# Turning the second norm's tiles with VectorE's block transposes and SBUF transfers in a state-space and feed-forward kernel

## The diff under test

In the first seven batches TensorE's transposes `T` are gone. VectorE turns each 32x32 block of a normed tile in place of them (`turn`) into `x2q`, which holds one pair of tiles. When both tiles of a pair are turned, SyncE's queue carries them with four SBUF to SBUF transfers of 128 KB, one for each group of 32 partitions, back into the pair's columns of `work`, so that each block's columns lie on 128 partitions. They are begun between that queue's loads and stores. ScalarE takes the high part from there, and GpSimd, no longer VectorE, the low part. The rows come out in another order, which a permuted copy of `Ws1` made on the host answers; the last batch keeps TensorE's transposes and permutes in `x1_norm`. The orders of all engines in `tail` and `body` are rewritten.

```diff
+        x2q = sb("x2q", [P, 4, 2 * P])
+        def wait_moved(eng, b, j):
+            eng.wait_ge(moved, 4 * 16 * (b * MS + j // 2 + 1))
+        def pair_of(i):
+            return work[:, 2 * i:2 * i + 2, :].rearrange("p s d -> p (s d)")
+        def moved_tile(j):
+            return pair_of(j // 2).rearrange("p (a s k i) -> p s a k i", a=4, s=2, k=KD)[:, j % 2, :, :, :]
+        def by_blocks(xT):
+            return xT.rearrange("p k (a i) -> p a k i", a=4)
...
             def one_pass(b, rep):          # SyncE
...
+                    if rep + 1 < NB:
+                        move(b, 2 * m)
                     if rep + 2 < NB:
                         load_next_x(b + 2, m)
+                    if rep + 1 < NB:
+                        move(b, 2 * m + 1)
                     eng.wait_ge(S["x1_ok"], body_at("x1_ok", b, m * MS + MS - 1))
                     eng.dma_start(x1_v[b][:, js, :], xres[:, js, :]).then_inc(S[f"x1_st{m}"], 16)
...
+            def move(b, i):                # SyncE
+                eng.wait_ge(S["turned"], body_at("turned", b, 2 * i + 1))
+                for a in range(4):
+                    eng.dma_start(pair_of(i)[:, a * 2 * P:(a + 1) * 2 * P], x2q[32 * a:32 * a + 32, :, :])
+                        .then_inc(moved, 16)
...
             def body(b, rep):              # TensorE
...
                 G(*a, 7)
-                T(*a, 0)
-                T(*a, 1)
                 Y(*a, 4)
                 H(*a, 0, 0)
+                H(*a, 0, 1)
                 Y(*a, 5)
-                H(*a, 0, 1)
                 B(*a, 0)
-                T(*a, 2)
-                T(*a, 3)
                 SG(*a, 0)
                 Y(*a, 6)
                 W1f(*a, 0, 0)
...
                 W2(*a, 2)
-                T(*a, 4)
-                T(*a, 5)
                 H(*a, 1, 0)
                 H(*a, 1, 1)
                 B(*a, 1)
+                SG(*a, 1)
                 W2(*a, 3)
-                T(*a, 6)
-                T(*a, 7)
-                SG(*a, 1)
...
             def tail(b, rep):              # TensorE; {k: scan step behind the k-th three matmuls}
-                G(*a, 0, {2: 0})
-                scan_step(*a, 1)
-                W1f(*a, 1, 0, {2: 2})
+                G(*a, 0, {0: 0, 1: 1, 2: 2})
+                W1f(*a, 1, 0)
...
             def body(b, rep):              # ScalarE
...
                 sig(*a, 0, 1)
-                hs(*a, 6)
                 x1_norm(*a, 3)
-                t_hi(*a, 2)
-                s_gate(*a, 0)
-                t_hi(*a, 3)
+                t_hi(*a, 1)
+                gate(*a, 7)
+                hs(*a, 6)
                 hs(*a, 7)
                 ones_in(*a, 1)
                 ft_hi(*a, 4)
+                t_hi(*a, 2)
+                t_hi(*a, 3)
                 ft_hi(*a, 5)
+                s_gate(*a, 0)
...
+            def turn(b, rep, j):           # VectorE
+                eng.wait_ge(S["xn2_ok"], body_at("xn2_ok", b, j))
+                if j % 2 == 0 and (b or j):
+                    wait_moved(eng, *divmod(b * L + j - 2, L))
+                eng.transpose(out=x2q[:, :, (j % 2) * P:(j % 2 + 1) * P].rearrange("p q (k i) -> p q k i", k=KD),
+                              in_=work[:, j, :].rearrange("p (k q r) -> p q k r", q=4, k=KD)).then_inc(S["turned"], 1)
...
+            def t_low(b, j):               # GpSimd
+                eng.wait_ge(S["t_hi"], body_at("t_hi", b, j))
+                eng.tensor_tensor(by_blocks(x2T_lo[:, j % MS, :, :]), moved_tile(j),
+                                  by_blocks(x2T_hi[:, j % MS, :, :]).bitcast(F32), ALU.subtract).then_inc(S["t_lo"], 1)
...
             def body(b):                   # GpSimd
...
                 h1_low(b + 1, 1, 1)
                 outs(b, 0)
+                t_low(b, 4)
+                t_low(b, 5)
+                t_low(b, 6)
+                t_low(b, 7)
+                z_rs(b, 2)
                 outs(b, 1)
```

More of the change, by code:

```diff
@@ L16, with build @@
 ROUTE_GAP = 16.5
-def build(nc, x, xt, A, AT, BwT, Bb, CwT, Cb, DwT, Db, s1T, s1b, s2T, s2b, gwT, gb, Ws1, Ws2, W1, W2, Wr, eye, out):
+def build(nc, x, xt, A, AT, BwT, Bb, CwT, Cb, DwT, Db, s1T, s1b, s2T, s2b, gwT, gb, Ws1p, Ws1, Ws2, W1, W2, Wr, eye, out):
     NB, T, D = x.shape
@@ L115, in build @@
                     gate_ok=L, hs_hi_ok=L, t_hi=L, relu_ok=NM * KF, sq_ok=NM * KF, zn_ok=L,
-                    scan_ok=15, hs_lo_ok=L, v_ok=L, v_var=L, vn_ok=L, x1_var=L, xn2_ok=L, t_lo=L, h2hi_ok=NM * KF,
+                    scan_ok=15, hs_lo_ok=L, v_ok=L, v_var=L, vn_ok=L, x1_var=L, xn2_ok=L, t_lo=L, h2hi_ok=NM * KF, turned=L,
                     z_var=L, z_nm=L,
@@ L131, in build @@
         x_first = sem("x_first")
+        moved = sem("pair_moved")
         zero_ok = sem("zero_ok")
@@ L237, in build @@
         FM_RING = (2, ["w10", "w11", "h00", "h01", "b0", "s0", "w00", "w01", "h10", "h11", "b1", "s1"])
-        TR_RING = (2, ["t0", "t1", "t2", "t3", "t4", "t5", "t6", "t7"])
         HF_RING = (2, ["w10", "w11", "h00", "h01", "w00", "w01", "h10", "h11"])
-        for size, order in (TM_RING, FM_RING, TR_RING, HF_RING):
+        for size, order in (TM_RING, FM_RING, HF_RING):
             assert len(order) % size == 0
@@ L272, in tr_bank @@
         def tr_bank(name):
-            return TR[slot(TR_RING, name)]
+            return TR[int(name[1]) % len(TR)]
         def hf_row(name):
@@ L290, in build @@
         FM_FREED = {"w": "sq_ok", "h": "h1_ok", "b": "u_ok", "s": "s_ok"}
-        TR_FREED = {"t": "t_lo"}
         HF_FREED = {"w": "h2lo_ok", "h": "h1lo_ok"}
@@ L375, in _ @@
             load("c", CwT, D)
-            load("f1", tiles(Ws1), FH)
+            load("f1", tiles(Ws1p), FH)
             load("f2", tiles(Ws2), D)
@@ L401, in norm_rows @@
                    .then_inc(S[f"rows_ld{m}"], 16)
+            def move(b, i):
+                eng.wait_ge(S["turned"], body_at("turned", b, 2 * i + 1))
+                for a in range(4):
+                    eng.dma_start(pair_of(i)[:, a * 2 * P:(a + 1) * 2 * P], x2q[32 * a:32 * a + 32, :, :])                       .then_inc(moved, 16)
             def one_pass(b, rep):
@@ L553, in T @@
             def T(b, rep, j):
-                wait_free(eng, TR_RING, f"t{j}", b, rep, TR_FREED)
+                if j >= len(TR):
+                    eng.wait_ge(S["t_lo"], body_at("t_lo", b, j - len(TR)))
                 eng.wait_ge(S["xn2_ok"], body_at("xn2_ok", b, j))
@@ L668, in tail @@
                 a = (b, rep)
-                G(*a, 0, {2: 0})
-                scan_step(*a, 1)
-                W1f(*a, 1, 0, {2: 2})
+                G(*a, 0, {0: 0, 1: 1, 2: 2})
+                W1f(*a, 1, 0)
                 scan_step(*a, 3)
[L673 to L676, removed]
+                W1f(*a, 1, 1, {0: 4})
+                G(*a, 1, {0: 5, 1: 6})
+                scan_step(*a, 7)
+                G(*a, 2, {1: 8, 2: 9})
+                scan_step(*a, 10)
+                W2(*a, 4)
+                scan_step(*a, 11)
+                W2(*a, 5)
                 scan_step(*a, 12)
-                W2(*a, 4)
-                W2(*a, 5)
-                G(*a, 3, {1: 13, 2: 14})
+                G(*a, 3, {2: 13})
                 W2(*a, 6)
+                scan_step(*a, 14)
                 W2(*a, 7)
@@ L885, in t_hi @@
             def t_hi(b, rep, j):
-                eng.wait_ge(S["t_done"], body_at("t_done", b, j))
+                if rep == NB - 1:
+                    eng.wait_ge(S["t_done"], j + 1)
+                else:
+                    wait_moved(eng, b, j)
                 if j == 0 and rep > 0:
@@ L891, in t_hi @@
                     eng.wait_ge(S["w1_done"], body_at("w1_done", b, KF * (j // MS) - 1))
-                eng.activation(x2T_hi[:, j % MS, :, :], tr_bank(f"t{j}")[:, :].rearrange("p (k n) -> p k n", n=P),
-                               ACT.Copy).then_inc(S["t_hi"], 1)
+                if rep == NB - 1:
+                    eng.activation(x2T_hi[:, j % MS, :, :], tr_bank(f"t{j}")[:, :].rearrange("p (k n) -> p k n", n=P),
+                                   ACT.Copy).then_inc(S["t_hi"], 1)
+                else:
+                    eng.activation(by_blocks(x2T_hi[:, j % MS, :, :]), moved_tile(j), ACT.Copy).then_inc(S["t_hi"], 1)
             def x1_norm(b, rep, j):
                 eng.wait_ge(S["x1_nm"], body_at("x1_nm", b, j))
-                eng.activation(work[:, j, :], xres[:, j, :], ACT.Identity, bias=nmx[:, j:j + 1], scale=rsx[:, j:j + 1])\
+                dst, src = work[:, j, :], xres[:, j, :]
+                if rep == NB - 1:
+                    dst = dst.rearrange("p (k r q) -> p k q r", k=KD, q=4)
+                    src = src.rearrange("p (k q r) -> p k q r", k=KD, q=4)
+                eng.activation(dst, src, ACT.Identity, bias=nmx[:, j:j + 1], scale=rsx[:, j:j + 1])\
                    .then_inc(S["xn2_ok"], 1)
@@ L972, in tail @@
                 hidden(*a, 1, 0)
+                gate(*a, 0)
                 hidden(*a, 1, 1)
                 hs(*a, 0)
```

(201 more changed lines are left out.)

## The computation

```python
# x: (8, 1024, 512) float32
def attn(x):                       # 128 states
    s = sigmoid(silu(x @ s_w1.T + s_b1) @ s_w2.T + s_b2)
    u = (x @ B_w.T + B_b) * s
    h_t = h_(t-1) @ A.T + u_t      # a scan over 1024 steps
    y = h @ C_w.T + C_b + x @ D_w.T + D_b
    return y * sigmoid(x @ g_w.T + g_b)

def ffn(x):                        # hidden width 256; 8 experts, whose weights are truncated to whole numbers
    return square(relu(x @ Ws1)) @ Ws2 + routed(x)

x = x + layernorm(attn(layernorm(x)))
x = x + layernorm(ffn(layernorm(x)))
```

## Baseline

| what | us |
|---|---|
| median of 3 runs | 836.48 (836.48 to 836.67) |
| the profiled execution's own time | 836.82 |
| its span | 835.0 |
| TensorE busy, whole span | 811.4 (97%) |
| VectorE busy | 620.4 (74%) |
| ScalarE busy | 344.3 (41%) |
| GpSimd busy | 400.7 (48%) |
| from 300 to 400 us, busy: TensorE, VectorE, ScalarE, GpSimd | 99.71, 77.04, 42.11, 50.02 |
| share of the DMA engines from 300 to 400 us | 0.32 |

### Profiler output for the unedited kernel

The page is one execution under the profiler, slowest core; times in us unless marked ns, Lnnn a source line. Parts: engine busy times, 40 slices in busy tenths (PEclk is TensorE's granted clock), DMA queues, the critical chain, the costliest instruction groups (busy, mean ns, idle before and its releaser), DMA issues. The chain is left out here.

```text
span 835.0 us, 11106 instructions
## 1 busy us (share of the span) xinstructions
PE 811.4 (97%) x3868; PEld 670.4 (80%) x3868; DVE 620.4 (74%) x1393; ACT 344.3 (41%) x555; POOL 400.7 (48%) x504
## 2 busy tenths in 40 slices
PE   7989999999999999999999999999999999999995
PEld 6778878887888878888788887888788887888873
DVE  7867886788858786678866888678976778744674
ACT  4524344353434444244543434444434344432343
POOL 1243545545435446264472554544644545624455
PEclk9999999999999999999999999999999999999998
DMA  8423214332225212362034421434222411122112
GB/s 286 168 99 155 101 51 151 113 141 102 100 102 192 111 52 102 111 243 101 0 127 163 165 102 50 148 105 152 101 102 101 174 79 51 51 102 102 50 51 102
DMA packets 23486, 95.18 MB, mean 114 GB/s; under 512 B 5123, under 2 KB 7555, under 8 KB 15622
## 3 DMA queue, kind: packets, MB, share of 16 engines
q1 hardware_dynamic: 22998, 94.27, 31.1%
q10 hardware_dynamic: 432, 0.20, 0.1%
HBM read 60.84 MB, written 33.61 MB: 113 GB/s over the span
## 5 line engine op out<-in xcount | busy, mean ns | idle before, releaser
L1899 POOL TENSOR_TENSOR xres<-work,xres 128x512 f32<-128x512 f32 x64 | 89.2, 1393 | 91.7 <-DVE work L1295 91.6
L472 PE MATMUL TM<-gw_hi,xT_hi 128*128 128x512 f32 x256 | 106.6, 416 | 0.0
L474 PE MATMUL TM<-gw_hi,xT_lo 128*128 128x512 f32 x256 | 100.7, 393 | 0.0
L472 PE MATMUL TM<-dw_hi,xT_hi 128*128 128x512 f32 x256 | 100.6, 393 | 0.0
L474 PE MATMUL TM<-dw_hi,xT_lo 128*128 128x512 f32 x256 | 100.2, 391 | 0.0
L473 PE MATMUL TM<-gw_lo,xT_hi 128*128 128x512 f32 x256 | 100.0, 391 | 0.0
L473 PE MATMUL TM<-dw_lo,xT_hi 128*128 128x512 f32 x256 | 99.7, 389 | 0.0
L1859 POOL TENSOR_TENSOR rsv<-rsv,negh 128x1 f32<-128x1 f32 x64 | 57.7, 901 | 65.2 <-DVE rsv L1291 64.7
L1903 POOL TENSOR_TENSOR work<-work,xres 128x512 f32<-128x512 f32 x62 | 79.1, 1292 | 10.6 <-ACT work L958 10.6
L958 ACT ACTIVATE work<-TM,nmz,rsz 128x512 f32<-128x512 f32 x62 | 48.3, 779 | 83.5 <-POOL nmz L1869 83.5
L1217 DVE TENSOR_TENSOR xin<-xin,norm_row 128x1024 f32<-128x1024 f32 x56 | 66.6, 1220 | 16.0 <-ACT norm_row L903 16.0
(11 more groups left out here) (174 smaller groups left out, 2112.6 us busy)
## 6 DMA issues: line engine op xcount, KB each, us to landing
xres<-in_x SPq DMA_DIRECT2D x16, 1024.0 KB, 5.9
x_scratch<-xres SPq DMA_DIRECT2D x16, 1024.0 KB, 3.9
xin<-in_x SPq DMA_DIRECT2D x15, 1024.0 KB, 5.1
out<-work SPq DMA_DIRECT2D x30, 512.0 KB, 3.4
xin<-in_x_t SPq DMA_DIRECT2D x14, 1024.0 KB, 5.7
rows_in<-ln_scratch SPq DMA_DIRECT2D x14, 512.0 KB, 4.7
xin<-in_x SPq DMA_DIRECT2D x2, 512.0 KB, 5.1
xres<-in_g_w_t SPq DMA_DIRECT2D x1, 1024.0 KB, 6.3
```

What stands on the lines that cost most here:

```text
L472: eng.matmul(ps, lhs[0], rhs[0], start=first, stop=False)
L474: return eng.matmul(ps, lhs[1], rhs[0], start=False, stop=last)
L1899: eng.tensor_tensor(xres[:, j, :], work[:, j, :], xres[:, j, :], ALU.add).then_inc(S["x1_ok"], 1)
```

## Timing with the edit

The edit saved 1.6% of the run time.

| what | before | after |
|---|---|---|
| median of 4 runs, us | 836.56 (836.48 to 836.67) | 822.71 (822.69 to 824.63) |
| ratio to before, 95% interval | 1 | 0.984 (0.9826 to 0.9853) |
| span of the profiled execution, us | 835.0 | 820.9 |
| TensorE busy in it, us | 811.4 | 789.0 |
| TensorE not busy (span less busy), us | 23.6 | 31.9 |

The kernel became 13.85 us faster, 1.6%. The last two rows show how: TensorE has 22.4 us less to do, and stands still 8.3 us longer. 22.4 - 8.3 = 14.1 us is the difference of the spans.

What follows compares the result with a forecast made beforehand. The prediction took TensorE to bound the kernel: 836.5 us less 24.4 us of transposes gives 812.1 us, and 5 us allowed for new waits makes 817 us, 8 in 10 between 810 and 832.

Steps and rivals of the forecast that it cites:

- What bounds the kernel, and what is taken off it: TensorE's queue mid-kernel: work taken off is time gained, one for one; 28 pairs at 0.87 us give 24.4 us.
- The new way's durations: Normed tile to low part: turn 0.6 to 0.8 us, four transfers, GpSimd pass 1.30 us; 5 to 6 us more latency.
- The room ahead of the first half's `W1f`: W1f(0,0) comes some 11 us after the start of Y(5); its last low part is ready about 10 us after it.
- The waits given back: New waits from the longer way: 0.7 us allowed in a batch, 5 us in all.
- The second half with as little room: The second half, twenty microseconds behind Y(7), has about as little room as the first half's W1f.

## Afterwards

### Why the prediction was nearly right

The prediction was 817 us, in a range of 810 to 832, and the time was 822.7: a gain of 13.85 us where 19.5 were forecast.

- **What bounds the kernel, and what is taken off it: held.** The prediction held that work taken off TensorE is gained one for one, as it was busy for 99.7 of 100 us in the middle of the kernel, and took 24.4 us for the 28 pairs of turned tiles. TensorE's busy time fell by 22.4 us, and 1.7 us of a lower clock stand within what is left, so 24.1 us were taken off. With the 224 transposes put back where they had been, unread, the kernel took 836.8 us again, as before the change: that shows that the gain comes from taking them away and not from the new orders by themselves.
- **The new way's durations: nearly held.** The turn was estimated at 0.6 to 0.8 us and took 0.70; GpSimd's pass was taken as 1.30 and took 1.29; its busy time was to grow by 73 us and grew by 64.9. The transfers took longer than the 3.4 us of a 512 KB store, from which they were sized: beginning four of them kept SyncE's queue for 2.50 us, and ScalarE started 4.8 us after the turn.
- **The room ahead of the first half's `W1f`: this step failed.** The prediction counted 11 us from the start of `Y(5)` (TensorE's output products of tile 5) to that product, and 10 us to its last low part. TensorE was free after 11.1 us (288.98 to 300.08), but the low part ended after 12.7 us (at 301.65). Two things were late. The high part was: the transfers took 4.8 us for 3.4, and the fourth tile's norm, which the prediction had directly behind a sigmoid, waited 2.22 us for its shift from GpSimd, whose first step waited for a small pass that VectorE ended only at 290.81 us. But GpSimd stood idle for the high part only 0.79 us. Its own queue was late as well: it was busy until 298.34 us, and then had two low passes to do, 2.52 us, where the prediction priced one of 1.30 us. By the rows that alone would have ended at 300.86 us, 11.9 us after the start of `Y(5)`. The prediction does not say how its 10 us are made up, so the miss of 2.7 us cannot be split among its terms.
- **The waits given back: mis-sized.** The prediction allowed 0.7 us of new waits a batch, 5 us in all, without a working. TensorE's wait for the low part grew from 2.3 to 11.6 us, and one stretch of 3.41 us at half of TensorE's clock, behind the longest of these waits, cost 1.7: 9.3 + 1.7 = 11.0 us. TensorE's other idle time was 1.0 us shorter in sum, which leaves 10.0 us. 24.1 - 10.0 = 14.1 us is the difference of the spans. The clock was no term of the prediction.
- **The second half with as little room: held.** The prediction gave it about as little room as the first, some 1 us. Its last low part came 0.49 us ahead of need in the batch read, and none of the seven batches waited there.

The main cause of the measured outcome: 24.1 us of transposes left the engine that is always busy, and 10.0 us came back because the new, longer way to the first half's `W1f` ends 1.5 to 1.9 us behind TensorE in each of seven batches. Two chains end there, within 0.20 us of each other in the batch read: the low part, through transfers and two passes on GpSimd, and the PSUM bank that `W1f` writes, freed by `u` (the scan's input) on VectorE, whose gate ScalarE computes behind the high parts that wait for the transfers. The bank freed early alone gave 822.3 us, the fourth tile's low part on VectorE instead of GpSimd alone 823.0 us, both together 817.5 us. Of the low part's chain the transfers are a part only: with the bank freed early, leaving them out took the waits from 11.3 to 6.9 us and the time to 818.5, though they take 4.8 us in each batch; most of that is hidden behind what ScalarE and GpSimd have to do first.

That the new way is hidden so far is the work of the order: with one TensorE product (`H(0,1)`, a quarter of the next batch's first hidden layer) put back behind `Y(5)` the kernel took 850.1 us, 13 us more than before the change.

What stays open: what would end the last 0.9 to 1.0 us of wait a batch. With the transfers left out it is not the fourth tile's norm: ScalarE came to the high parts 3.9 us after the turn had ended, without a wait. With the transfers there, and the low part on VectorE, ScalarE still waited 0.75 us for them in the batch read. No run moved the norm, or `v_rs(5)`, the small pass of GpSimd's just ahead of the two low passes.

### What to carry to other kernels

Here work taken off an engine that is always busy was a gain of its full time less the hole that the longer replacement left. Put the removed work back with nobody to read it, and the trace shows both numbers. When a wait has one name in the list of waits, look for the second chain that ends just before it: here either repair alone gained 0.4 us or nothing, and both gained 5.2. A latency is paid only where the next engine stands idle for it: the transfers took 4.8 us, and GpSimd waited 0.79. And an order that hides latency is part of such a change, so it has to be costed with it.

### What the runs showed of the hardware

- Some of VectorE's passes lasted longer beside a pass of GpSimd's. With the transfers left out, the norm `attn_norm(5)` took 1.52 us for 0.55 and the small low part `hs_low(7)` 1.35 for 0.29, each beside a pass of GpSimd's of about 1.3 us that had begun first. `u`, which reads one input from PSUM, kept its 0.74 us, and so did the turn its 0.71 us beside GpSimd's passes. The Trainium skill (SBUF — State Buffer, Who interferes with whom) says that VectorE and GpSimd share one pair of SBUF ports as an exclusive lock, that a VectorE instruction with two SBUF inputs contends there with a GpSimd instruction that reads SBUF, and that a VectorE instruction in a 2-port mode does too, in which case whoever issues second is blocked for the other's whole length. The traces agree with this, as 1.52 and 1.35 us are close to a whole pass of GpSimd's. That is how leaving out the transfers began to make the kernel slower, 831.8 us for 822.7: `u` stood behind these two passes, and TensorE's waits for it of 1.9 us were followed by six stretches at half clock, which cost 10.2 us.
- The granted clock fell to half (1.2 GHz) after some waits and not after others. In the changed kernel one of the seven waits ahead of `W1f`, the longest with 1.9 us, was followed by 3.41 us at half, which cost 1.7 us; the others, of 1.5 to 1.7 us, were not. Without transfers six such stretches came with seven waits of 1.9 to 2.0 us, and the wait without one was the longest, so the length alone does not decide. With `H(0,1)` put back behind `Y(5)`, and waits of 2.7 to 3.0 us, every one of the seven batches had one. The kernel before, whose waits there were 0.3 us at most, had none in its trace until its end.
- Four transfers of 128 KB on one queue took longer than one of 512 KB: each issue took SyncE's queue 0.6 us and each landed 2.7 us (median) behind its issue, so ScalarE started 4.7 us after the first was begun; a store of 512 KB landed after 3.4 us (median).
